# A column scan on one core: GpSimd takes one of four element-wise operations for three pairs of tiles of the first state

## The chip, the core and the metric

The kernel runs on one core of one Trainium2 chip. The metric is the time of one execution on the device in microseconds (us), and lower is better. The engines of the core are TensorE (PE in the profile, its weight loads PEld), VectorE (DVE), ScalarE (ACT), GpSimd (POOL) and SyncE (SP, which here only starts transfers). They run on their own and wait for each other by semaphores.

## What is computed

The input is an image batch of 4 images, 1024 channels, 32 rows and 32 columns. Three gating layers (each a group norm, statistics per channel, a median over channels and a sigmoid) change it to `x = gate * norm + x`. The last layer is a scan over the columns, forward and then backward, on the normed image:

```python
def step(prev, x_i):
    y = jnp.einsum('oc,nch->noh', Wc, prev) + conv_b[None, :, None]
    y = jnp.where(y >= 0, y, prelu_a * y)
    cur = y + x_i
    return (cur, cur)
x = jnp.moveaxis(feature, 3, 0)
_, fwd_rest = jax.lax.scan(step, x[0], x[1:])
fl = jnp.concatenate([x[0:1], fwd_rest], axis=0)
_, bwd_rest = jax.lax.scan(step, fl[-1], fl[:-1], reverse=True)
```

So there are 62 steps, each a product of a 1024 x 1024 matrix with the state (1024 channels x 128 positions: 4 images times 32 rows), and each needs the state of the step before. The first state is column 0 of the normed image. The result is the scan plus the gated image.

## The kernel before

**Layout.** Channels lie on the 128 partitions in 8 tiles (`CT = 8`). `x_sb` holds the whole image in SBUF, `[128, tile, column, 128 positions]`. The gating layers work on small statistics only. What they come to is kept as a scale and a shift per channel and image: `g_scale` and `g_shift` for the normed image.

**A state in two halves.** TensorE multiplies in a format of fewer bits (`fp32r`), so a state goes to it as a high half `s_hi`, the rounded value, and a low half `s_lo`, the value less its high half. Weights are split in the same way (`w_hi`, `w_lo`). For one tile of channels and one half of the outputs, three matmuls are made (lines 677, 680, 683): `s_hi` with `w_hi`, `s_hi` with `w_lo`, `s_lo` with `w_hi`. A step has 8 tiles times 2 halves times 3, that is 48 matmuls, and some transposes (line 699) that turn the result back.

**The first state** is made on VectorE by `first_state`, in five groups: tile 0 alone, tile 1 alone, and three pairs of tiles (2 and 3, 4 and 5, 6 and 7). A group has four operations: column 0 times `g_scale` into `stage_col` (line 1177; called the multiply below), `stage_col` plus `g_shift` into `s_hi`, rounded as it is written (line 1178, the high add), `stage_col` plus `g_shift` in place (line 1181, the full add), and `stage_col` less `s_hi` into `s_lo` (line 1184, the subtraction). The high add waits for the multiply (`link`), the subtraction for the full add (semaphore `column_added`). The scale and shift operands are broadcast over 32 rows, but lie in SBUF like the rest.

**Who waits for it.** TensorE's `first_step` takes tile 0 and tile 1 for both output halves, and then for the first half waits for `state_ready` 2 before tiles 2 and 3, for 3 before tiles 4 and 5, for 4 before tiles 6 and 7. Each subtraction raises `state_ready` by one. After the last of these products TensorE goes on with the second half, and then the steps follow each other with no break.

**Behind it on VectorE** stands `norm_column(1, 0)`: column 1 of the image times `g_scale`, then plus `g_shift`, each over 8 tiles (128 x 1024, lines 1089 and 1092). It must be done when the first step's product is added to column 1 (line 1129). SyncE also waits for `state_ready` 4 before it loads another column into `stage_col`, which is needed some hundred microseconds later.

**GpSimd** adds columns in pairs at the start (line 401), and in the gating layers splits the weights (line 429, `w_lo = w_raw - w_hi`) and makes some small constants (lines 436 to 442). Its queue is at its end when the scan begins.

Of the kernel before, what the change touches and what calls it, by code (L numbers as in the profile page):

```python
# [6 lines left out]
def gated_norm_and_column_scan_kernel(nc, x_cols, w_t, gate_params, conv_bias, prelu_slope, out_cols):  # L7
# [7 lines left out]
    fp32 = mybir.dt.float32  # L15
# [4 lines left out]
    ALU = mybir.AluOpType  # L20
# [41 lines left out]
    with ctx:  # L62
        def sb(name, shape, dt=fp32):
            return ctx.enter_context(nc.sbuf_tensor(name, shape, dt))
# [4 lines left out]
        def sem(name):  # L69
            return ctx.enter_context(nc.semaphore(name))  # L70
# [77 lines left out]
        s_hi = sb("s_hi", [P, CT, NH], fp32r)  # L148
        s_lo = sb("s_lo", [P, CT, NH], fp32r)
# [75 lines left out]
        column_added = sem("column_added")  # L225
        hi_written = sem("hi_written")
        state_ready = sem("state_ready")
# [27 lines left out]
        def column(w, ct0=0, cts=CT):  # L255
            return x_sb[:, ct0:ct0 + cts, bass.ds(w, 1), :].rearrange("p c w m -> p c (w m)")

        def by_image(col):
            return col.rearrange("p c (n h) -> p c n h", n=N)
# [14 lines left out]
        def copies(k):  # L274

            pair = x_sb[:, k, COPY_COL:COPY_COL + 2, :].rearrange("p w m -> p (w m)")
            each = unit[:, :, k, :].rearrange("p n c -> p c n").unsqueeze(3).broadcast_to([P, CT, N, MARKS])
            return pair.rearrange("p (c n j) -> p c n j", n=N, j=MARKS), each
# [12 lines left out]
        stage_col = stage[:, :].rearrange("p (c m) -> p c m", c=CT)  # L291
# [38 lines left out]
        def _(pool):  # L330
# [94 lines left out]
            def split_low():  # L425

                for q in itertools.islice(w_thirds, 1):
                    pool.wait_ge(w_hi_done, q // 3 + 1)
                    pool.tensor_tensor(w_third(w_lo, q), w_third(w_raw, q), w_third(w_hi, q).bitcast(fp32), ALU.subtract)\
                        .then_inc(w_lo_done, 1)  # L430

            def fold_params():

                pool.wait_ge(params_loaded, 48)
                for layer in range(LAYERS):
                    pool.tensor_scalar(params[:, layer, NSTAT, :], params[:, layer, NSTAT, :], BN_DIV, 0.0,
                                       ALU.mult, ALU.add).then_inc(folded, 1)
                pool.tensor_scalar(neg_bias[:, :], bias[:, :], -1.0, 0.0, ALU.mult, ALU.add).then_inc(signs_ready, 1)
                pool.tensor_scalar(neg_slope[:, :], slope[:, :], -1.0, 0.0, ALU.mult, ALU.add).then_inc(signs_ready, 1)
                pool.wait_ge(folded, LAYERS)  # L440
                for layer in range(LAYERS):
                    pool.tensor_tensor(params[:, layer, 0:NSTAT, :], params[:, layer, 0:NSTAT, :],
                                       params[:, layer, NSTAT, :].unsqueeze(1).broadcast_to([P, NSTAT, CT]),
                                       ALU.mult).then_inc(folded, 1)

            for layer in range(LAYERS):

                pool.wait_ge(unit_ready, 2 * layer + 2)
                pool.tensor_copy(*copies(2)).then_inc(pool_copied, 1)
                pool.wait_ge(spread_high, layer + 1)  # L450
                split_low()
                for k in range(1, ROUNDS):
                    pool.wait_ge(thr_ready, layer * (ROUNDS - 1) + k)
                    split_low()
                if layer == 0:
                    fold_params()


        @block.scalar
# [333 lines left out]
        def _(dve):  # L793
# [12 lines left out]
            def link(ins):  # L806

                after(mark(ins))
# [363 lines left out]
            def first_state(ct0, cts, shifted, nth, high=None):  # L1172

                part = slice(ct0, ct0 + cts)
                scale, shift = (v[:, :, part].rearrange("p n c -> p c n").unsqueeze(3)
                                .broadcast_to([P, cts, N, H]) for v in (g_scale, g_shift))
                link(dve.tensor_tensor(by_image(stage_col[:, part, :]), by_image(column(0, ct0, cts)), scale, ALU.mult))
                written = dve.tensor_tensor(by_image(s_hi[:, part, :]), by_image(stage_col[:, part, :]), shift, ALU.add)  # L1178
                if high:
                    written.then_inc(high, 1)  # L1180
                dve.tensor_tensor(by_image(stage_col[:, part, :]), by_image(stage_col[:, part, :]), shift, ALU.add)\
                    .then_inc(shifted, 1)
                dve.wait_ge(shifted, nth)
                return dve.tensor_tensor(s_lo[:, part, :], stage_col[:, part, :],  # L1184
                                         s_hi[:, part, :].bitcast(fp32), ALU.subtract)

            first_state(0, 1, first_shifted, 1, first_high).then_inc(first_ready, 1)
            first_state(1, 1, column_added, 1).then_inc(state_ready, 1)
            for q in range(1, 4):
                first_state(2 * q, 2, column_added, q + 1).then_inc(state_ready, 1)  # L1190
            dve.wait_ge(x_back, 16)
            norm_column(1, 0)
            dve.wait_ge(norm_ready, 1)
# [64 lines left out]
```

## Time and profile before

| what | value |
|---|---|
| median of 3 runs | 862.54 us (862.22 to 862.8) |
| the profiled execution | 862.8 us, with a span of 861.1 us |
| mean granted TensorE clock | 0.999 |
| busy share: PE, DVE, ACT, POOL | 97%, 77%, 48%, 8% |
| first product of the scan | starts at 108.43 us |

The span is the time from the first instruction to the last by the profiler, and 1.7 us of the execution lie outside it. Times inside the trace count from the span's start. A busy share is a mean over the whole span: the gating layers (up to 108 us) and the scan (from there on) have different limits.

### The profile page before, as it was taken

To read this page: it belongs to the slowest core of one execution; us is meant where nothing else is said; L and a number is where in the kernel's file an instruction comes from. 1 tells how busy PE (TensorE), PEld (TensorE's weight loads), DVE (VectorE), ACT (ScalarE), POOL (GpSimd) and SP (SyncE) were. 2 spreads that over 40 slices of the span, in tenths; PEclk is the share of its full clock that TensorE was granted. 3 is DMA by queue.
4 is the path that set the end of the run, shared out by engine and by line. 5 is a ranking of instruction groups with operands and counts; after the bars stand their busy time and mean duration, and the time that the engine had idled before them with its cause. 6 is when DMAs were issued, how large, how long until landed. Compare 5 with 4: busy or idle time off the path is not lost.

```text
span 861.1 us, 13814 instructions
## 1 busy us (share of the span) xinstructions
PE 837.6 (97%) x4062; PEld 662.6 (77%) x4062; DVE 660.2 (77%) x1461; ACT 413.6 (48%) x1375; POOL 67.7 (8%) x106
## 2 busy tenths in 40 slices
PE   7888899999999999999999999999999999999998
PEld 6743478888888888888888888888888888888886
DVE  6977887776766767677776778778787888778887
ACT  6964324544454444544445444544445444454444
POOL 8963300000000000000000000000000000000000
PEclk9999999999999999999999999999999999999999
DMA  9940200000000000000000023332233313332233
GB/s 375 418 188 0 98 26 1 0 0 0 0 0 0 0 0 0 0 0 0 0 0 0 30 68 97 97 97 65 81 97 97 94 58 92 97 97 81 66 97 98
DMA packets 70654, 56.34 MB, mean 65 GB/s; under 512 B 1904, under 2 KB 66416, under 8 KB 68720
## 3 DMA queue, kind: packets, MB, share of 16 engines
q1 hardware_dynamic: 70640, 56.17, 19.6%
q8 instruction: 7, 0.11, 0.1%
q14 instruction: 7, 0.06, 0.0%
HBM read 39.39 MB, written 16.78 MB: 65 GB/s over the span
## 4 chain that ended last, share of the span: by engine, by line
PE 88%; POOL 5%; DVE 4%; ACT 1%; issue 1%; POOLq 0%; DVEq 0%
PE ps_prods L677 27%; PE ps_prods L683 27%; PE ps_prods L680 27%; PE ps_turns L699 6%; POOL pairs L401 3%; ACT stage L500 1%; DVE below_flags L1027 1%; DVE cells L1040 0%; PE ps_below L598 0%; PE ps_values L629 0%; PE ps_group L640 0%; POOL stage L394 0%; POOL stage L397 0%; PE ps_second L662 0%; DVE gate L1082 0%
## 5 line engine op out<-in xcount | busy, mean ns | idle before, releaser
L677 PE MATMUL ps_prods<-w_hi,s_hi 128*128 128x512 f32 (+1 forms) x1000 | 404.6, 405 | 0.2 <-DVE s_hi L1178 0.2
L680 PE MATMUL ps_prods<-w_lo,s_hi 128*128 128x512 f32 (+1 forms) x1000 | 402.7, 403 | 0.0
L683 PE MATMUL ps_prods<-w_hi,s_lo 128*128 128x512 f32 (+1 forms) x1000 | 392.7, 393 | 0.0
L527 ACT ACTIVATE act_buf<-ps_prods 128x256 f32<-128x256 f32 x247 | 81.6, 383 | 352.8 <-PE ps_prods L683 352.8
L1129 DVE SCALAR_TENSOR_TENSOR x_sb<-act_buf,x_sb 128x256 f32 (+1 forms) x247 | 105.2, 426 | 153.6 <-ACT act_buf L534 143.5
L677 PEld LDWEIGHTS ps_prods<-w_hi,s_hi 128*128 128x128 f32 x1000 | 188.4, 188 | 39.5 <-DVE s_lo L1184 1.4
L683 PEld LDWEIGHTS ps_prods<-w_hi,s_lo 128*128 128x128 f32 x1000 | 188.8, 189 | 38.5 <-DVE s_lo L1184 0.2
L680 PEld LDWEIGHTS ps_prods<-w_lo,s_hi 128*128 128x128 f32 x1000 | 189.1, 189 | 32.3
L534 ACT ACTIVATE act_buf<-ps_turns,bias 128x128 f32<-128x128 f32 x494 | 157.0, 377 | 51.6 <-PE ps_turns L699 51.6
L540 ACT ACTIVATE ps_below<-ps_turns,neg_bias 128x128 f32<-128x128 f32 x494 | 152.4, 362 | 0.0
L1136 DVE SCALAR_TENSOR_TENSOR x_sb<-ps_below,neg_slope,x_sb 128x256 f32 (+1 forms) x247 | 118.8, 481 | 5.4
L1104 DVE TENSOR_TENSOR s_lo<-x_sb,s_hi 128x256 fp32r<-128x256 f32 x244 | 103.8, 425 | 8.4
L699 PEld LDWEIGHTS ps_turns<-ident,act_buf 128*128 128x128 f32 x494 | 69.0, 140 | 33.5
L699 PE MATMUL ps_turns<-ident,act_buf 128*128 128x128 f32 x494 | 93.8, 272 | 0.0
L1098 DVE TENSOR_SCALAR s_hi<-x_sb 128x256 fp32r (+1 forms) x244 | 70.9, 291 | 4.2
L1169 DVE TENSOR_TENSOR x_sb<-x_sb,stage 128x1024 f32 (+1 forms) x31 | 38.0, 1226 | 3.2
L579 PE MATMUL ps_below<-ones_bf 128*128 128x512 bf16 x160 | 39.7, 378 | 0.0
L1092 DVE TENSOR_TENSOR x_sb<-x_sb,g_shift 128x1024 f32 (+1 forms) x31 | 38.0, 1226 | 1.1
L1162 DVE TENSOR_TENSOR stage<-stage,a_shift 128x1024 f32<-128x1024 f32 x31 | 38.0, 1225 | 1.1
L1159 DVE TENSOR_TENSOR stage<-stage,a_scale 128x1024 f32<-128x1024 f32 x31 | 37.8, 1219 | 0.0
L1089 DVE TENSOR_TENSOR x_sb<-x_sb,g_scale 128x1024 f32 (+1 forms) x31 | 37.8, 1219 | 0.0
L839 DVE TENSOR_REDUCE half_max<-x_sb 128x4 f32<-128x2048 f32 (+1 forms) x16 | 35.4, 2213 | 0.0
(198 smaller groups left out, 346.0 us busy)
## 6 DMA issues: line engine op xcount, KB each, us to landing
stage<-x_cols SPq DMA_DIRECT2D x31, 512.0 KB, 4.0
out_cols<-x_sb SPq DMA_DIRECT2D x31, 512.0 KB, 4.8
x_sb<-x_cols SPq DMA_DIRECT2D x15, 1024.0 KB, 19.8
w_raw<-w_t SPq DMA_DIRECT2D x8, 512.0 KB, 19.2
x_sb<-x_cols SPq DMA_DIRECT2D x1, 2048.0 KB, 8.1
x_sb<-x_cols SPq DMA_DIRECT2D x2, 512.0 KB, 27.1
out_cols<-x_sb SPq DMA_DIRECT2D x4, 128.0 KB, 2.1
params<-gates SPq DMA_DIRECT2D x1, 60.0 KB, 14.4
```

The lines of the kernel that those rows point to most:

```text
L527: act.activation(act_buf[:, half], ps_prod[c if bank is None else bank][:, half], ACT.Copy) .then_inc(raw_copied, 1)
L534: last = act.activation(act_buf[:, (2 * r + j) * P:(2 * r + j + 1) * P], ps_turn[r][:, j * P:(j + 1) * P], ACT.Identity, bias=bias[:, ct:c ...
L540: last = act.activation(ps_below[:, r * 512 + j * P:r * 512 + (j + 1) * P], ps_turn[r][:, j * P:(j + 1) * P], ACT.Relu, bias=neg_bias[:, c ...
L579: pe.matmul(bank[:, :], ones_bf[:, :], ones_bf[:, :].unsqueeze(1).broadcast_to([P, 4, P]), start=True, stop=True)
L677: pe.matmul(out, s_hi[:, k, :], w_hi[:, k, w_cols], start=(k == 0), stop=False)
L680: pe.matmul(out, s_hi[:, k, :], w_lo[:, k, w_cols], start=False, stop=False)
L683: return pe.matmul(out, s_lo[:, k, :], w_hi[:, k, w_cols], start=False, stop=(k == CT - 1))
L699: last = pe.transpose(ps_turn[r][:, j * P:(j + 1) * P], act_buf[:, q * P:(q + 1) * P], ident[:, :])
L1098: dve.tensor_scalar(s_hi[:, ct0:ct0 + 2, :], pair, 1.0, None, ALU.mult)\
L1104: dve.tensor_tensor(s_lo[:, ct0:ct0 + 2, :], pair, s_hi[:, ct0:ct0 + 2, :].bitcast(fp32), ALU.subtract).then_inc(state_ready, 1)
L1129: dve.scalar_tensor_tensor(col, y, 0.0, col, ALU.max, ALU.add).then_inc(above_added, 1)
L1136: dve.scalar_tensor_tensor(col, below, neg_slope[:, 0:1], col, ALU.mult, ALU.add)\
```

## The change

For the three pairs of tiles, VectorE no longer makes the subtraction. It makes the multiply, the high add and the full add, and goes on to the next group. GpSimd gets three subtractions at the end of its queue, each behind a wait for `column_added`, which the full add on VectorE raises; and each raises `state_ready` as VectorE's subtraction did. Tiles 0 and 1 are made as before.

```diff
+            def first_low(q):
+
+                pair = slice(2 * q, 2 * q + 2)
+                pool.wait_ge(column_added, q + 1)
+                pool.tensor_tensor(s_lo[:, pair, :], stage_col[:, pair, :], s_hi[:, pair, :].bitcast(fp32), ALU.subtract)\
+                    .then_inc(state_ready, 1)
+
...
+            for q in range(1, 4):
+                first_low(q)
...
                 dve.tensor_tensor(by_image(stage_col[:, part, :]), by_image(stage_col[:, part, :]), shift, ALU.add)\
                     .then_inc(shifted, 1)
+                if cts > 1:
+                    return
                 dve.wait_ge(shifted, nth)
                 return dve.tensor_tensor(s_lo[:, part, :], stage_col[:, part, :],
                                          s_hi[:, part, :].bitcast(fp32), ALU.subtract)
...
             for q in range(1, 4):
-                first_state(2 * q, 2, column_added, q + 1).then_inc(state_ready, 1)
+                first_state(2 * q, 2, column_added, q + 1)
```

On VectorE, before, from the full add of tiles 4 and 5 to the first operation of the first step (`stage` is the tensor under `stage_col`; what stands in brackets is the semaphore waited for):

```order
L1181 TENSOR_TENSOR stage<-stage,g_shift 128x256
L1184 TENSOR_TENSOR s_lo<-stage,s_hi 128x256 [waits column_added]
L1177 TENSOR_TENSOR stage<-x_sb,g_scale 128x256
L1178 TENSOR_TENSOR s_hi<-stage,g_shift 128x256 [waits dve_link]
L1181 TENSOR_TENSOR stage<-stage,g_shift 128x256
L1184 TENSOR_TENSOR s_lo<-stage,s_hi 128x256 [waits column_added]
L1089 TENSOR_TENSOR x_sb<-x_sb,g_scale 128x8x128 [waits x_back]
L1092 TENSOR_TENSOR x_sb<-x_sb,g_shift 128x8x128 [waits norm_scaled]
L1129 SCALAR_TENSOR_TENSOR x_sb<-act_buf,x_sb 128x2x128 [waits biased,norm_ready]
```

The same stretch of VectorE's queue now:

```order
L1190 TENSOR_TENSOR stage<-stage,g_shift 128x256
L1186 TENSOR_TENSOR stage<-x_sb,g_scale 128x256
L1187 TENSOR_TENSOR s_hi<-stage,g_shift 128x256 [waits dve_link]
L1190 TENSOR_TENSOR stage<-stage,g_shift 128x256
L1098 TENSOR_TENSOR x_sb<-x_sb,g_scale 128x8x128 [waits x_back]
L1101 TENSOR_TENSOR x_sb<-x_sb,g_shift 128x8x128 [waits norm_scaled]
L1138 SCALAR_TENSOR_TENSOR x_sb<-act_buf,x_sb 128x2x128 [waits biased,norm_ready]
```

The two subtractions are gone, and with them their waits: behind a full add now stands, with no wait, the multiply of the next pair, and behind the last full add the multiply of column 1. On GpSimd, the end of the queue, before (-) and now (+):

```order
 L429 TENSOR_TENSOR w_lo<-w_raw,w_hi 128x341 x2
 L429 TENSOR_TENSOR w_lo<-w_raw,w_hi 128x342
+L450 TENSOR_TENSOR s_lo<-stage,s_hi 128x256 x3
 L62 UNCONDITIONAL_BRANCH
```

Three subtractions of 128 x 256 stand behind the last piece of the weight split; nothing else on GpSimd follows them.

## Rows read from the trace of the kernel before

**Rows 1.** The page: busy time, granted clock in 40 slices, chain that ended last.

```profile
PE 837.6 (97%) x4062; PEld 662.6 (77%) x4062; DVE 660.2 (77%) x1461; ACT 413.6 (48%) x1375; POOL 67.7 (8%) x106
...
PEclk9999999999999999999999999999999999999999
...
PE 88%; POOL 5%; DVE 4%; ACT 1%; issue 1%; POOLq 0%; DVEq 0%
```

**Rows 2.** Chain that ended last, in order of time: start us, us, what.

```profile
114.84 0.45 PE ps_prods L677
...
848.03 0.32 PE ps_prods L677
```

**Rows 3.** Timeline, TensorE, first step: start us, us, instruction, idle before and releaser.

```profile
111.61 0.19 PEld L677 LDWEIGHTS ps_prods<-w_hi,s_hi 128*128 128x128 f32 x1 [0.37 <-DVE s_lo L1184]
...
114.79 0.19 PEld L677 LDWEIGHTS ps_prods<-w_hi,s_hi 128*128 128x128 f32 x1 [0.37 <-DVE s_lo L1184]
...
111.95 0.39 PE L680 MATMUL ps_prods<-w_lo,s_hi 128*128 128x512 f32 x1
...
112.88 0.40 PE L683 MATMUL ps_prods<-w_hi,s_lo 128*128 128x512 f32 x1
```

**Rows 4.** Timeline, VectorE, first states and column 1.

```profile
110.67 0.42 DVE L1181 TENSOR_TENSOR stage<-stage,g_shift 128x256 f32<-128x256 f32 x1
111.13 0.42 DVE L1184 TENSOR_TENSOR s_lo<-stage,s_hi 128x256 fp32r<-128x256 f32 x1
111.47 0.42 DVE L1177 TENSOR_TENSOR stage<-x_sb,g_scale 128x256 f32<-128x256 f32 x1
...
114.65 1.22 DVE L1089 TENSOR_TENSOR x_sb<-x_sb,g_scale 128x1024 f32<-128x1024 f32 x1
115.91 1.23 DVE L1092 TENSOR_TENSOR x_sb<-x_sb,g_shift 128x1024 f32<-128x1024 f32 x1
118.37 0.43 DVE L1129 SCALAR_TENSOR_TENSOR x_sb<-act_buf,x_sb 128x256 f32<-128x256 f32 x1 [1.24 <-ACT act_buf L534]
```

**Rows 5.** GpSimd's groups by form: busy us, mean ns of one, idle before.

```profile
L401 POOL TENSOR_TENSOR pairs<-x_sb 128x512 f32<-128x512 f32 x2 | 2.5, 1278 | 0.0
L429 POOL TENSOR_TENSOR w_lo<-w_raw,w_hi 128x341 fp32r<-128x341 f32 x16 | 14.6, 911 | 5.4 <-DVE cells L1040 4.2 <-PE ps_values L629 1.2
L365 POOL TENSOR_TENSOR cells<-ident 128x64 f32<-128x64 f32 x1 | 0.3, 318 | 0.0
L436 POOL TENSOR_SCALAR params<-params 128x8 f32<-128x8 f32 x3 | 0.5, 201 | 0.1
```

**Rows 6.** Timeline in the second gating layer, VectorE and GpSimd side by side.

```profile
70.91 0.18 DVE L831 SCALAR_TENSOR_TENSOR unit<-t,tall 128x32 f32<-128x32 f32 x1
...
71.11 0.18 DVE L1004 TENSOR_TENSOR scaled<-a_scale,grow 128x32 f32<-128x32 f32 x1
71.16 0.50 POOL L449 COPY x_sb<-unit 128x256 f32<-128x256 f32 x1 [6.18 <-DVE unit L831]
71.22 0.18 DVE L1005 TENSOR_TENSOR a_shift<-a_shift,pulled 128x32 f32<-128x32 f32 x1
...
72.24 0.91 POOL L429 TENSOR_TENSOR w_lo<-w_raw,w_hi 128x342 fp32r<-128x342 f32 x1 [0.58 <-PE ps_values L629]
...
72.73 0.46 DVE L1031 TENSOR_TENSOR t<-cent 128x32 f32<-128x32 f32 x1
```

**Rows 7.** VectorE's groups by form, gating layers: a same-shaped operation beside GpSimd's weight split.

```profile
L1038 DVE TENSOR_TENSOR rooted_mean<-cent,rstd 128x32 f32<-128x32 f32 x3 | 1.4, 455 | 0.0
```

**Rows 8.** Timeline in the first gating layer, VectorE and GpSimd.

```profile
63.73 0.36 DVE L1053 TENSOR_TENSOR spread<-unit,floors 128x192 f32<-128x192 f32 x1
63.77 0.38 POOL L438 TENSOR_SCALAR neg_bias<-bias 128x8 f32<-128x8 f32 x1
...
64.12 0.38 DVE L1055 SCALAR_TENSOR_TENSOR spread<-spread,unit 128x192 f32<-128x192 f32 x1
```

**Rows 9.** Timeline, TensorE, while the image is loaded.

```profile
26.72 2.05 PE L598 MATMUL ps_below<-pairs 128*128 128x128 f32 x16 [1.23 <-POOL pairs L401]
```

## The prediction

> **What bounds the kernel now.** I read the page first: TensorE is busy 97% of the span, the chain that ended last is 88% TensorE, and its clock stands at its upper level, 2.4 GHz, in all 40 slices [rows 1]. The chain in order of time then says from where on this holds: from the products of tiles 6 and 7 at 114.84 us it stays with TensorE to the last step, past 848 us [rows 2]. So whatever makes those products start later moves the end by as much, and whatever makes them earlier is worth only as much. That is the one number to find.
>
> What do they wait for now? In TensorE's timeline the weight load for tiles 2 and 3 starts at 111.61 and the one for tiles 6 and 7 at 114.79, each after 0.37 us idle, released by VectorE's subtraction [rows 3]. VectorE makes the first states back to back: its subtraction of the first pair ends at 111.13 + 0.42 = 111.55 [rows 4], and TensorE starts 0.06 later. A pair of tiles is six matmuls: 0.34 from the first to the second (111.61 to 111.95), then (112.88 - 111.95) / 4 = 0.2325 each, so 0.34 + 5 x 0.2325 = 1.50 us [rows 3]. VectorE's period is (114.65 - 111.47) / 2 = 1.59 (norm_column's multiply stands where a third pair's would) [rows 4]. VectorE is thus slower than TensorE by 0.09 us per pair, and no more than 2 x 0.09 = 0.18 us, 0.02% of the time, can be won here at all, even if the subtraction cost nothing extra elsewhere.
>
> **What the change removes and adds.** VectorE loses three subtractions. An operation that waits for the one ahead starts 0.03 to 0.05 after its end (114.65 + 1.22 = 115.87, next at 115.91); one that doesn't wait starts 0.34 after the start of the one ahead, 0.08 before its end (111.13 to 111.47) [rows 4]. GpSimd gets three subtractions of 128x256. No such row exists; the nearest are 0.318 us for 64 elements and 0.911 for 341 of the same kind of operation, with 1.278 for 512 [rows 5]. The slopes are 0.593 / 277 and 0.367 / 171, both 2.14 ns per element, so 0.911 - 85 x 0.00214 = 0.73 us; the bounds are 0.32 and 0.91. It lies near the upper row on a straight line through three, so I take 0.73. GpSimd starts 0.07 after what it waits for (70.91 + 0.18 = 71.09, copy at 71.16) [rows 6].
>
> **The two engines side by side.** This is the term that decides. While GpSimd splits weights from 72.24 to 73.15, VectorE's product of two 128x32 tensors takes 0.46 and ends at 73.19; the same shape at 71.11 takes 0.18 [rows 6]. Three more of that shape in that place take 0.455 on average [rows 7]. It goes the other way too: GpSimd's small operation on 128x8 takes 0.38 instead of 0.20 [rows 5, 8] when it falls behind VectorE's operation of two SBUF inputs that ends at 63.73 + 0.36 = 64.09; it ends at 64.15. So these operations take turns, and the one that comes second ends at (end of the first) + (its own free time) - 0.14: 73.15 + 0.18 - 0.14 = 73.19, and 64.09 + 0.20 - 0.14 = 64.15. Who gets the turn? The GpSimd copy that asked at 71.16 came behind VectorE's operation at 71.22 too, which followed without a wait, which kept its free 0.18: the copy ended at 71.66, 0.26 after that operation [rows 6]. But where VectorE itself had to wait for its own result, at 64.09, GpSimd got in ahead of the operation at 64.12 [rows 8].
>
> All three VectorE operations that are left, and both of norm_column, have two inputs in SBUF. So GpSimd's subtraction will not lie beside them.
>
> The Trainium skill, page "SBUF — State Buffer", section "Who interferes with whom", says that a VectorE instruction with two SBUF inputs contends with a GpSimd instruction that reads SBUF, and that the second blocks fully until the first is done. Rows 6 and 8 agree that they take turns, but show an overlap of 0.14 at each handover; taken at its word the page would add 5 x 0.14 = 0.70 us to the sum below.
>
> **The sum,** from the first pair's full add, which stands where it stood, 110.67 to 111.09 [rows 4]:
> - The next pair's multiply follows with no wait: 111.01 to 111.43. GpSimd asks at 111.16, comes second, and ends at 111.43 + 0.73 - 0.14 = 112.02. TensorE takes tiles 2 and 3 at 112.08, 0.47 later than before.
> - The second pair's high add waits for its multiply, so GpSimd is ahead of it: it ends at 112.02 + 0.42 - 0.14 = 112.30; full add to 112.64; third pair's multiply to 112.98. GpSimd's second ends at 112.98 + 0.59 = 113.57. TensorE, done with its six matmuls at 112.08 + 1.50 = 113.58, goes on at about 113.63.
> - In the same way the third pair: high add to 113.85, full add to 114.19. Behind it now stands norm_column's multiply over 1024 elements, 1.22 us, with no wait: 114.11 to 115.33. GpSimd's third asks at 114.26, comes second, and ends at 115.33 + 0.59 = 115.92.
> - TensorE takes tiles 6 and 7 at 115.98 instead of 114.79: **+1.19 us**, after some 0.8 us idle.
>
> VectorE's own period is thus 1.55 instead of 1.59: the time given up by the subtractions comes back as waiting for GpSimd, and each result comes later, the last most, since it stands behind the long multiply. The rest is covered. norm_column's add ends at 115.92 + 1.23 - 0.14 = 117.01, and VectorE first needs its column at 118.37 + 1.19, after an idle stretch of 1.24 [rows 4]. The transfer that SyncE starts at `state_ready` 4 is for the backward scan. GpSimd has nothing behind. TensorE idles 1.23 us at 26.72 while the image loads [rows 9] with the clock still at its upper level [rows 1], so 0.8 us costs nothing more.
>
> The profiled execution takes 862.8 us, so the sum is 864.0; it is 0.26 above the median of the runs, 862.54, and I predict the median: 862.54 + 1.19 = **863.7 us**. A measurement of this kernel can tell about 0.2%, 1.7 us, from no change, so this counts as the same, if not by far. With GpSimd's subtraction at its upper bound, three handovers in a row are each 0.18 later: +1.73, 864.3. At its lower bound, 0.32, the turns shorten by 0.41 each: -1.23, which is no delay at all, and TensorE's own limit of -0.18 then holds: 862.4.
>
> **The rivals.**
> - *No turns for these operations* (chance 0.13). The rows show it for small VectorE operations and for copies and weight splits on GpSimd, none with operands broadcast over rows. Then GpSimd's results come at 111.16 + 0.73 = 111.89 and, with VectorE's period down to 1.14, at 113.03 and 114.17. TensorE starts at 111.95, runs 18 matmuls through, and reaches tiles 6 and 7 at 111.95 + 0.34 + 11 x 0.2325 = 114.85: 862.5 us. The skill's page "Advanced Engine Details and Errata", section "Mode Summary", speaks only of VectorE's two-port modes as interfering with GpSimd, and a two-input operation is in none of them; by it alone this rival would be the forecast. Rows 6 and 7 speak against it.
> - *GpSimd also loses the turn to norm_column's add* (0.15; slower). It waits for the multiply, 0.04 after its end, as the operation at 64.12 did, which went second. If it gets in first, GpSimd's third ends at 115.37 + 1.23 + 0.59 = 117.19, TensorE at 117.25: +2.46, 865.0 us. It decides from an idle stretch of more than 1.4 us before tiles 6 and 7 on.
> - *GpSimd loses every turn until VectorE is idle* (0.05; slower). VectorE then runs unhindered to the end of norm_column: full adds at 111.09, 112.23 and 113.37, the two long operations 113.29 to 115.78. GpSimd's first ends at 116.37 and TensorE has 12 matmuls, 2.9 us, before tiles 6 and 7, at about 119.3: +4.5, 867.0 us (862.54 + 4.5). Against it: 64.09 [rows 8].
> - *Faster* (0.03): no mechanism here gives over 0.18 us.
>
> **How the numbers follow.** The likeliest case, with 0.64, is the sum, 863.7. The range reaches down to the case without turns and up past the lost turn: 862.3 to 865.2, which leaves out the last two and little else. Slower by over 0.2% means over 864.3: both lost-turn cases, 0.20, and 0.05 for a subtraction on GpSimd at 0.91: 0.25. Faster 0.03, the same 0.72.
>
> **What the profile after would show.** GpSimd's three subtractions at about 0.86, 0.85 and 1.66 us from their starts to their ends (their free time and the wait for VectorE); the high adds of the second and third pair at 0.8 us instead of 0.42; TensorE's weight loads for tiles 2, 4 and 6 released by GpSimd, the last near 116.0 after 0.8 us idle. If the high adds stay at 0.42, there were no turns. If norm_column's add stays at 1.23, GpSimd's third came after it. If TensorE reaches tiles 6 and 7 before 115, the sum is wrong as a whole; if the delay there is 1.2 us but the end has not moved, the step that passes it on to the end is.

## The result, and the profile after

The changed kernel takes 863.99 us (median of 22 runs), the kernel before 862.92 us in the runs beside them: 1.07 us more, a ratio of 1.0013 with a 95% interval of 1.0007 to 1.0019. The interval leaves out 1, so the difference is real, but it is under the 0.2% that the prediction took for one that counts. Forecast were +1.19 us and "the same".

The page of the changed kernel first: busy time by engine, and the granted clock.

```profile
PE 838.4 (97%) x4062; PEld 662.5 (77%) x4062; DVE 659.7 (76%) x1458; ACT 412.7 (48%) x1375; POOL 71.1 (8%) x109
...
PEclk9999999999999999999999999999999999999999
```

Beside [rows 1] VectorE has three instructions less and GpSimd three more, and the clock has not moved. VectorE's busy time hardly fell, from 660.2 to 659.7, although 3 x 0.42 us of work left it; GpSimd's rose by 3.4, although three subtractions of its own need 2.2. The difference is time in which an instruction counts as busy while it waits for the other engine. The timeline of the first states shows where (all engines, but of TensorE only the weight loads that waited; start us, us, instruction, idle before and releaser); it answers to [rows 3, 4].

```profile
110.80 0.42 DVE L1190 TENSOR_TENSOR stage<-stage,g_shift 128x256 f32<-128x256 f32 x1
111.13 0.42 DVE L1186 TENSOR_TENSOR stage<-x_sb,g_scale 128x256 f32<-128x256 f32 x1
111.29 0.84 POOL L450 TENSOR_TENSOR s_lo<-stage,s_hi 128x256 fp32r<-128x256 f32 x1 [11.14 <-DVE stage L1190]
111.59 0.83 DVE L1187 TENSOR_TENSOR s_hi<-stage,g_shift 128x256 fp32r<-128x256 f32 x1
112.19 0.19 PEld L686 LDWEIGHTS ps_prods<-w_hi,s_hi 128*128 128x128 f32 x1 [0.83 <-POOL s_lo L450]
...
112.34 0.41 DVE L1190 TENSOR_TENSOR stage<-stage,g_shift 128x256 f32<-128x256 f32 x1
112.68 0.41 DVE L1186 TENSOR_TENSOR stage<-x_sb,g_scale 128x256 f32<-128x256 f32 x1
112.83 0.86 POOL L450 TENSOR_TENSOR s_lo<-stage,s_hi 128x256 fp32r<-128x256 f32 x1 [0.70 <-DVE stage L1190]
113.12 0.85 DVE L1187 TENSOR_TENSOR s_hi<-stage,g_shift 128x256 fp32r<-128x256 f32 x1
113.74 0.19 PEld L686 LDWEIGHTS ps_prods<-w_hi,s_hi 128*128 128x128 f32 x1 [0.33 <-POOL s_lo L450]
113.90 0.41 DVE L1190 TENSOR_TENSOR stage<-stage,g_shift 128x256 f32<-128x256 f32 x1
114.23 1.21 DVE L1098 TENSOR_TENSOR x_sb<-x_sb,g_scale 128x1024 f32<-128x1024 f32 x1
114.39 1.64 POOL L450 TENSOR_TENSOR s_lo<-stage,s_hi 128x256 fp32r<-128x256 f32 x1 [0.70 <-DVE stage L1190]
115.48 1.63 DVE L1101 TENSOR_TENSOR x_sb<-x_sb,g_shift 128x1024 f32<-128x1024 f32 x1
116.08 0.19 PEld L686 LDWEIGHTS ps_prods<-w_hi,s_hi 128*128 128x128 f32 x1 [1.11 <-POOL s_lo L450]
...
119.66 0.43 DVE L1138 SCALAR_TENSOR_TENSOR x_sb<-act_buf,x_sb 128x256 f32<-128x256 f32 x1 [2.55 <-ACT act_buf L543]
```

Read it as a chain of turns. GpSimd's first subtraction starts at 111.29 beside a multiply that VectorE began at 111.13, and ends at 112.13. VectorE's high add, which should take 0.42 us, starts at 111.59 and ends at 112.42, 0.29 after GpSimd. The second round is the same. In the third, GpSimd stands behind the 1024-element multiply and takes 1.64 us. The weight loads of TensorE are released by GpSimd each time, the last at 116.08 after 1.11 us without one. VectorE's first operation of the first step (119.66) comes after 2.55 us idle, so what column 1 lost is hidden.

Whole traces differ in where the scan begins (108.43 before, 108.55 after). So I compare a stretch within each: from the first product of the scan to the last product of the first output half, that is the 30th matmul, the last that needs the first states. TensorE's timeline has the two ends; before:

```profile
108.43 0.50 PE L677 MATMUL ps_prods<-w_hi,s_hi 128*128 128x512 f32 x1 [0.16 <-DVE s_hi L1178]
...
116.06 0.40 PE L683 MATMUL ps_prods<-w_hi,s_lo 128*128 128x512 f32 x1
```

and after:

```profile
108.55 0.50 PE L686 MATMUL ps_prods<-w_hi,s_hi 128*128 128x512 f32 x1 [0.16 <-DVE s_hi L1187]
...
117.34 0.39 PE L692 MATMUL ps_prods<-w_hi,s_lo 128*128 128x512 f32 x1
```

That is 7.63 us before and 8.79 after, +1.16, against +1.07 in the medians. The two agree within 0.1 us, so the delay went through to the end. The experiments below are read by this stretch too; it comes from one trace of each kernel.

### The profile page after: what moved, and what is told of

Same layout as the page of the kernel before. It is cut to its first block, busy times and chain, and to the rows that moved or that the text cites. A ratio compares the mean times of both kernels' runs of the same rounds, so it can differ in the third digit from the quotient of the medians.

```text
span 862.6 us, 13814 instructions
## 1 busy us (share of the span) xinstructions
PE 838.4 (97%) x4062; PEld 662.5 (77%) x4062; DVE 659.7 (76%) x1458; ACT 412.7 (48%) x1375; POOL 71.1 (8%) x109
## 4 chain that ended last, share of the span: by engine, by line
PE 87%; DVE 5%; DMA 3%; SPq 2%; ACT 2%; issue 1%; POOLq 0%; POOL 0%; ACTq 0%; DVEq 0%
PE ps_prods L686 27%; PE ps_prods L692 27%; PE ps_prods L689 26%; PE ps_turns L708 6%; DMA x_sb<-x_cols 3%; SPq L299 2%; ACT stage L509 1%; DVE below_flags L1036 1%; DVE cells L1049 0%; PE ps_values L638 0%; ACT ps_prods L479 0%; PE ps_group L649 0%; DVE s_hi L1187 0%; POOLq L62 0%; ACT ps_turns L479 0%
```

## The experiments

The theory: a VectorE operation with two inputs in SBUF and a GpSimd operation that reads SBUF take turns, so the work that was moved is not done beside VectorE's, and the last of it comes behind a long multiply. The rivals: GpSimd's subtraction is simply longer and further away (0.74 instead of 0.42 us, and a hop between engines), whatever VectorE does; or it is any access of the two engines, not the second SBUF input, that takes turns. The timelines below show only the rows that the reading needs.

**1. VectorE holds column 1 back.**

```diff
             dve.wait_ge(x_back, 16)
+            dve.wait_ge(state_ready, 4)
             norm_column(1, 0)
```

> The changed kernel, but VectorE waits for GpSimd's third subtraction before it starts the multiply of column 1. By turns (the theory): the third subtraction has nothing long ahead of it and takes its free 0.73 us; TensorE reaches tiles 6 and 7 some 0.34 us later than before the change (the 0.47 us that tiles 2 and 3 are late, less what TensorE catches up), not 1.2 us, so the time is 0.3 us above the kernel before and 0.8 us below the changed one; the multiply and add of column 1 end near 117.6 us and are still hidden. If GpSimd were just slow, or the hop between engines cost, whatever stands behind (the rival): no gain over the changed kernel, 1.1 us above before.

Measured: 862.6 us against 862.24 us before on that chip (ratio 1.0004, 0.9995 to 1.0013): +0.36. Its timeline:

```profile
114.44 0.74 POOL L450 TENSOR_TENSOR s_lo<-stage,s_hi 128x256 fp32r<-128x256 f32 x1 [0.70 <-DVE stage L1190]
115.23 0.19 PEld L686 LDWEIGHTS ps_prods<-w_hi,s_hi 128*128 128x128 f32 x1 [0.22 <-POOL s_lo L450]
115.28 1.23 DVE L1098 TENSOR_TENSOR x_sb<-x_sb,g_scale 128x1024 f32<-128x1024 f32 x1 [0.92 <-POOL s_lo L450]
```

With nothing beside it the subtraction takes 0.74 us, which is its free price; beside the long multiply it took 1.64. This is what the theory expected; the rival expected no gain. VectorE idles for 0.92 us, and the kernel gains by it: 7.89 us in the stretch against 8.79 of the changed kernel, and +0.36 against +1.07 in the medians. So 0.9 of the 1.16 us is the turn behind the long multiply.

**2. GpSimd subtracts for two pairs, VectorE for the third** (with a semaphore `last_low` of its own for TensorE, and a wait and a one-element write on GpSimd that raise `state_ready` afterwards; VectorE waits for that before the first step). `low=True` keeps the subtraction on VectorE; the diff leaves out how it is passed, and the waits.

```diff
-            for q in range(1, 4):
+            for q in range(1, 3):
                 first_low(q)
...
-                pe.wait_ge(state_ready, 4)
+                pe.wait_ge(last_low, 1)
...
-                first_state(2 * q, 2, column_added, q + 1)
+                if q < 3:
+                    first_state(2 * q, 2, column_added, q + 1)
+            dve_low = first_state(6, 2, column_added, 4, low=True)
+            dve_low.then_inc(last_low, 1)
```

> One part of the change: GpSimd subtracts for the first two pairs, VectorE for the third, which TensorE waits for by a semaphore of its own. By turns: tiles 2 and 3 are 0.47 us late and tiles 4 and 5 0.4 us as in the changed kernel, the third pair's subtraction ends on VectorE near 114.65 us and is no longer waited for, so TensorE reaches tiles 6 and 7 when it is done with 4 and 5: 0.34 us later than before, 0.8 us under the changed kernel. If the delay comes in equal parts from the three hops between engines (the rival): two thirds of the changed kernel's, 0.7 us above before.

Measured: 862.45 against 862.24 us (1.0003, 0.9994 to 1.0012): +0.21; in the stretch 7.84, also +0.21.

```profile
113.05 0.84 DVE L1190 TENSOR_TENSOR s_hi<-stage,g_shift 128x256 fp32r<-128x256 f32 x1
...
113.67 0.19 PEld L689 LDWEIGHTS ps_prods<-w_hi,s_hi 128*128 128x128 f32 x1 [0.32 <-POOL s_lo L451]
...
114.27 0.43 DVE L1198 TENSOR_TENSOR s_lo<-stage,s_hi 128x256 fp32r<-128x256 f32 x1
...
114.93 0.40 PE L695 MATMUL ps_prods<-w_hi,s_lo 128*128 128x512 f32 x1
115.16 0.40 PE L689 MATMUL ps_prods<-w_hi,s_hi 128*128 128x512 f32 x1
```

The high adds are stretched as in the changed kernel, and still the delay is small. The delay is not in equal parts from three hops, which would be 0.7. The first two come to 0.2, and not to the 0.34 expected: before the change TensorE restarts at tiles 6 and 7, with 0.34 us to its second matmul (114.79 to 115.13), and here it runs through (its first matmul for tiles 6 and 7 starts at 115.16, 0.23 us after the one ahead, and the next follows at the same pace), so 0.1 us of what I counted as delay was paid before as well.

**3. Scale and shift in PSUM, with the change.** The two small tensors are written to PSUM and copied to SBUF after column 1, so that each VectorE operation beside GpSimd has one input in SBUF. The diff leaves out column 1's two operations, which read them in the same way, and the two copies.

```diff
+        p_scale = ps_group[:, 320:320 + N * CT].rearrange("p (n c) -> p n c", n=N)
+        p_shift = ps_group[:, 384:384 + N * CT].rearrange("p (n c) -> p n c", n=N)
...
-                    rooted(g_scale[:, :, :], two, scaled[:, :, :])
+                    rooted(p_scale, two, scaled[:, :, :])
...
-                    link(rooted(g_shift[:, :, :], two, pulled[:, :, :]))
+                    link(rooted(p_shift, two, pulled[:, :, :]))
...
-                                .broadcast_to([P, cts, N, H]) for v in (g_scale, g_shift))
+                                .broadcast_to([P, cts, N, H]) for v in (p_scale, p_shift))
```

> The changed kernel, but the scale and shift that the first states and column 1 read lie in PSUM, so that each VectorE operation beside GpSimd's subtractions has one input in SBUF and one in PSUM (two small copies bring them to SBUF after column 1). If what takes turns is the second SBUF input (the theory): the high adds of the second and third pair take their free 0.42 us or near it, GpSimd's subtractions 0.73 us, and TensorE reaches tiles 6 and 7 within 0.2 us of before: the time of the kernel before, 1.1 us under the changed one. If any VectorE operation takes turns with GpSimd, or writes do (the rival): high adds near 0.83 us, the third subtraction near 1.64 us, and about 1.1 us above before as in the changed kernel.

**4. Scale and shift in PSUM, without the change:** the same edit to the kernel before.

> The kernel before (all subtractions on VectorE) with scale and shift in PSUM as in the run beside it: the price of the operand's place alone. Both theories: within 0.2 us of the kernel before; if VectorE is slower with an operand in PSUM, that shows here as a period over 1.59 us per pair and has to be taken off the other run.

Measured: 862.17 us with the change (0.9999, 0.999 to 1.0008), 862.36 without (1.0002, 0.9993 to 1.0011), 862.24 before. The third run's timeline, and after it two rows of the fourth's:

```profile
110.94 0.74 POOL L452 TENSOR_TENSOR s_lo<-stage,s_hi 128x256 fp32r<-128x256 f32 x1 [11.09 <-DVE stage L1192]
111.22 0.42 DVE L1189 TENSOR_TENSOR s_hi<-stage,ps_group 128x256 fp32r<-128x256 f32 x1
...
111.73 0.19 PEld L688 LDWEIGHTS ps_prods<-w_hi,s_hi 128*128 128x128 f32 x1 [0.71 <-POOL s_lo L452]
...
113.01 1.21 DVE L1205 TENSOR_TENSOR x_sb<-x_sb,ps_group 128x1024 f32<-128x1024 f32 x1
113.17 0.74 POOL L452 TENSOR_TENSOR s_lo<-stage,s_hi 128x256 fp32r<-128x256 f32 x1 [0.38 <-DVE stage L1192]
113.23 0.40 PE L688 MATMUL ps_prods<-w_hi,s_hi 128*128 128x512 f32 x1
...
114.61 0.40 PE L688 MATMUL ps_prods<-w_hi,s_hi 128*128 128x512 f32 x1
```

```profile
111.50 0.41 DVE L1179 TENSOR_TENSOR stage<-x_sb,ps_group 128x256 f32<-128x256 f32 x1
111.63 0.19 PEld L679 LDWEIGHTS ps_prods<-w_hi,s_hi 128*128 128x128 f32 x1 [0.35 <-DVE s_lo L1186]
```

All three subtractions lie fully beside VectorE's work, the third under the same long multiply, and none is stretched: 0.74 and 0.42. So it is the second SBUF input of VectorE's operation that made them take turns. In the stretch both runs take 7.55 us. That is the other half of the answer: even with no turns the moved work gains nothing. The first pair reaches TensorE 3.50 us after the first product of the scan (108.23 to 111.73), against 3.14 in run 4 (108.49 to 111.63), since GpSimd's subtraction is longer and further away. From there on the results come faster than TensorE uses them, it runs through, and that gives the 0.36 us back.

**5. and 6. The multiply of column 1 in two halves,** without and with a wait between them (the diff is that of the sixth run; in the fifth the condition is `if h and False`, so that there is no wait). The add over all tiles, which the diff leaves out, follows as before, once both halves are done.

```diff
-            norm_column(1, 0)
+            for h in range(2):
+                if h and True:
+                    dve.wait_ge(half_scaled, 1)
+                half = slice(4 * h, 4 * h + 4)
+                dve.tensor_tensor(by_image(column(1, 4 * h, 4)), by_image(column(1, 4 * h, 4)),
+                                  over_rows(g_scale[:, :, half], 4), ALU.mult)\
+                    .then_inc(norm_scaled if h else half_scaled, 1)
```

> The changed kernel, but the multiply of column 1 is cut into two halves of four tiles, the second behind the first with no wait. By turns as the prediction has them (GpSimd loses the turn to a VectorE operation that follows without a wait): GpSimd's third subtraction still comes behind both halves, takes about 1.65 us, and the time is that of the changed kernel or 0.1 us more, 1.1 to 1.2 us above before. If the turn goes to who asked first (the rival): the third subtraction comes between the halves, takes 0.73 plus the rest of one half, about 1.15 us, the second half is stretched to about 1.1 us, and the time is 0.6 us above before.

> As the run with two halves, but the second half waits for the end of the first, which costs VectorE about 0.1 us. By turns as the prediction has them: GpSimd gets in at that wait, its third subtraction takes about 1.15 us, TensorE reaches tiles 6 and 7 about 0.5 us earlier than in the changed kernel, 0.6 us above before. If GpSimd waits for any queue of VectorE operations to run dry (the rival): 1.65 us and 1.1 us above before, as with no wait.

Measured: 864.28 us without the wait (1.0007, 0.9998 to 1.0016) and 864.29 with it (1.0009, 1.0 to 1.0018), before 863.59 on that chip: +0.7 both; in the stretch 8.27 both, +0.64. Without the wait (the view puts the two halves into one row, x2; they take 0.68 and 1.22 us):

```profile
114.29 1.82 DVE L1208 TENSOR_TENSOR x_sb<-x_sb,g_scale 128x512 f32<-128x512 f32 x2
114.45 1.12 POOL L451 TENSOR_TENSOR s_lo<-stage,s_hi 128x256 fp32r<-128x256 f32 x1 [0.69 <-DVE stage L1191]
...
115.62 0.19 PEld L687 LDWEIGHTS ps_prods<-w_hi,s_hi 128*128 128x128 f32 x1 [0.59 <-POOL s_lo L451]
```

The rival of the fifth run is right, and the prediction's reading of who gets the turn is wrong. GpSimd got in between two halves that follow each other with no wait, and the wait of the sixth run changed nothing (also 1.12 us). In the fifth run GpSimd had asked at 114.45, and the second half starts at 114.89 (114.29 + 1.82 - 1.22): with this lead of 0.44 us the turn went to who asked first.

**7. GpSimd writes and reads nothing.**

```diff
-                pool.tensor_tensor(s_lo[:, pair, :], stage_col[:, pair, :], s_hi[:, pair, :].bitcast(fp32), ALU.subtract)\
-                    .then_inc(state_ready, 1)
+                pool.memset(s_lo[:, pair, :].bitcast(fp32), 0.0).then_inc(state_ready, 1)
```

> The changed kernel, but GpSimd writes zeros into the low halves of the three pairs and reads nothing, so the low half of the first state is left out for tiles 2 to 7. If it is reads that take turns (the theory): the high adds of the second and third pair take their free 0.42 us, and TensorE is not late for tiles 6 and 7. If any GpSimd operation on SBUF takes turns with a VectorE operation of two SBUF inputs (the rival): the high adds are stretched by the length of the zero write, some 0.1 to 0.2 us each.

Measured: one run, 862.17 us; the trace counts here.

```profile
111.46 0.42 DVE L1185 TENSOR_TENSOR stage<-x_sb,g_scale 128x256 f32<-128x256 f32 x1
111.60 0.31 POOL L450 MEMSET s_lo<- 128x256 f32 x1 [11.11 <-DVE stage L1189]
111.91 0.42 DVE L1186 TENSOR_TENSOR s_hi<-stage,g_shift 128x256 fp32r<-128x256 f32 x1
...
112.73 0.31 POOL L450 MEMSET s_lo<- 128x256 f32 x1 [0.81 <-DVE stage L1189]
...
113.71 1.22 DVE L1097 TENSOR_TENSOR x_sb<-x_sb,g_scale 128x1024 f32<-128x1024 f32 x1
113.86 0.31 POOL L450 MEMSET s_lo<- 128x256 f32 x1 [0.82 <-DVE stage L1189]
```

and the two ends of its stretch:

```profile
108.88 0.50 PE L685 MATMUL ps_prods<-w_hi,s_hi 128*128 128x512 f32 x1 [0.19 <-DVE s_hi L1186]
...
116.02 0.39 PE L691 MATMUL ps_prods<-w_hi,s_lo 128*128 128x512 f32 x1
```

The write takes 0.31 us each time, under the long multiply as well, and no VectorE operation is stretched. Writes of GpSimd alone do not take turns with these operations. The stretch is 7.14 us, 0.49 less than before the change. That is no gain to be had as it stands, since the low halves are left out; but it shows how much room the waits of TensorE leave here.

**8. PSUM operands, VectorE for the first pair, GpSimd for two,** as a version that might beat both (the edit of run 3, and):

```diff
-            for q in range(1, 4):
+            for q in range(2, 4):
                 first_low(q)
...
-                first_state(2 * q, 2, column_added, q + 1)
+                made = first_state(2 * q, 2, column_added, q + 1, low=(q == 1))
+                if q == 1:
+                    made.then_inc(state_ready, 1)
```

> The version that the earlier runs point to: scale and shift in PSUM, VectorE subtracts for the first pair, which TensorE waits for, and GpSimd for the second and third, which then come before TensorE needs them. By turns through the second SBUF input: no stretched operation, TensorE reaches tiles 2 and 3 as before and idles no more after, so it is done with the first half 0.15 to 0.2 us earlier than the kernel before: 0.02%, to be seen in the trace, too small for the times. If operands in PSUM and GpSimd's reads do get in each other's way (the rival): stretched operations and no such gain.

Measured: 863.58 us, before 863.59 on that chip (1.0, 0.9991 to 1.0009); in the stretch 7.74, 0.11 more than before. A miss.

```profile
112.86 0.42 DVE L1192 TENSOR_TENSOR stage<-stage,ps_group 128x256 f32<-128x256 f32 x1
...
113.36 0.73 POOL L452 TENSOR_TENSOR s_lo<-stage,s_hi 128x256 fp32r<-128x256 f32 x1 [12.68 <-DVE stage L1192]
...
114.14 0.19 PEld L688 LDWEIGHTS ps_prods<-w_hi,s_hi 128*128 128x128 f32 x1 [0.71 <-POOL s_lo L452]
```

Nothing is stretched, but the second pair's full add ends where it ended before the change (it has the first pair's subtraction ahead of it), and from there GpSimd needs 0.08 + 0.73 + 0.05 to TensorE's start where VectorE needs about 0.5. I had left this out. The stretches side by side, with what the medians say:

| kernel | first and 30th product start at, us | stretch, us | minus before | median minus before |
|---|---|---|---|---|
| before | 108.43, 116.06 | 7.63 | | |
| changed | 108.55, 117.34 | 8.79 | +1.16 | +1.07 |
| 1: column 1 held back | 108.60, 116.49 | 7.89 | +0.26 | +0.36 |
| 2: two pairs | 108.48, 116.32 | 7.84 | +0.21 | +0.21 |
| 3: PSUM operands, changed | 108.23, 115.78 | 7.55 | -0.08 | -0.07 |
| 4: PSUM operands, before | 108.49, 116.04 | 7.55 | -0.08 | +0.12 |
| 5: two halves, no wait | 108.62, 116.89 | 8.27 | +0.64 | +0.69 |
| 6: two halves, wait | 108.77, 117.04 | 8.27 | +0.64 | +0.70 |
| 7: zero write, low halves left out | 108.88, 116.02 | 7.14 | -0.49 | one run |
| 8: PSUM operands, two pairs | 109.06, 116.80 | 7.74 | +0.11 | -0.01 |

The medians alone could not have separated most of these (their intervals are about 0.09% to either side, 0.8 us); the stretch does, and the medians agree with it within 0.2 us. Runs 5 and 6, whose GpSimd rows are the same, give the same stretch.

## Why the prediction was right

- **What bounds.** The delay at tiles 6 and 7 went through to the end: 1.16 us in the stretch, 1.07 in the medians.
- **The price of the subtraction.** 0.73 us by interpolation, 0.74 measured with nothing beside it.
- **The sum.** GpSimd's three were forecast at about 0.86, 0.85 and 1.66 us from start to end and took 0.84, 0.86 and 1.64. The high adds were to take about 0.8 and took 0.83 and 0.85. norm_column's add was blocked as forecast, 1.63 us, and hidden behind the 2.55 us for which VectorE idled after it.
- **Turns.** Shown by taking them away in two ways: with one SBUF input in VectorE's operations (run 3), and with no reads on GpSimd (run 7). The Trainium skill, page "SBUF — State Buffer", section "Who interferes with whom", has both conditions: an instruction of VectorE with at most one SBUF input, outside its two-port modes, does not contend, and one with two contends only with a GpSimd instruction that reads. Runs 3 and 7 agree. On the length the trace decides: the second operation ended 0.13 to 0.16 us sooner than the end of the first and its own free time would have it, six times in a row (the first: 111.13 + 0.42 + 0.74 = 112.29 against 112.13). Five of these stand in the sum, which is why it came to 1.19 and not 1.9.
- **The rivals.** No turns: refuted by the high adds, but what it would do was well estimated: in run 3, which has no turns, tiles 6 and 7 come 6.38 us after the first product of the scan (108.23 to 114.61), and the rival had 6.42 (108.43 to 114.85). GpSimd losing to norm_column's add, or to everything: neither came.
- **What was wrong: the most that can be won.** The prediction puts it at 0.18 us, from six matmuls of 1.50 us. That counts the 0.34 us from the first to the second matmul of a pair as TensorE's own pace, but it is paid only where TensorE has stopped: in run 3 it runs through and takes 1.38 us for a pair (113.23 to 114.61). VectorE's period of 1.59 is thus slower by about 0.2 per pair, not 0.09, and run 7 has a stretch that is 0.49 us shorter than before. The forecast is a delay and did not hang on it; the lower end of the range did, which should have been some 0.3 us lower.
- **What was wrong: "Who gets the turn?".** From the copy at 71.16 us [rows 6] I read that GpSimd comes behind an operation that follows without a wait. Run 5 shows that it need not: with a lead of 0.44 us it came first. The forecast did not hang on it, since in the changed kernel each multiply had started 0.16 us before GpSimd asked, and asking first gives the same order; but the chances given to the lost-turn rivals did. The trace of before had the row that would have told me, the same place one layer later:

```profile
89.68 0.40 POOL L449 COPY x_sb<-unit 128x256 f32<-128x256 f32 x1 [8.07 <-DVE unit L831]
89.74 0.39 DVE L1005 TENSOR_TENSOR a_shift<-a_shift,pulled 128x32 f32<-128x32 f32 x1
```

Here the copy starts 0.06 us ahead of the same VectorE operation, and goes first; in [rows 6] it starts 0.06 ahead as well, and goes second. At that distance it fell one way and then the other, and I had taken one of two for a rule. Why it fell so at 71.16 is open.

## What to carry to other kernels

Here an element-wise operation moved from VectorE to GpSimd was not done in parallel, as long as both sides read two SBUF tensors. In another kernel, look for rows where one engine's operation is longer beside the other's, and if there are such, add the two durations (here less some 0.14 us at each handover). Ask what will stand ahead of the moved operation then; a long operation that used to be behind it costs most of its length (here 0.9 of the delay of 1.16 us, for a multiply of 1.21). And see first what can be won at all, with the matmuls at the pace at which they run through: here about 0.5 us of 862 (run 7), and run 3 takes no less than run 4, so even without turns the move gains none of it.

## What was not expected of the hardware

An operand in PSUM cost VectorE nothing here: the multiply and the adds took 0.41 to 0.42 us on 128x256 with either, and column 1's two operations 1.21 and 1.22 us in run 3, against 1.22 and 1.23 before. So moving a small operand to PSUM took VectorE's operations out of the way of GpSimd's reads for no price but two copies of 0.18 us each, which were hidden. And GpSimd's zero write of 128x256 took the same 0.31 us beside VectorE's operations each of the three times.
